# TensorE's near gather moved ahead of the spread scores and the turned probabilities

## What was changed

In TensorE's body the near gather of group i-1 is issued behind the scores and ahead of the spread scores and the turned probabilities; before, it was the last of the body. No instruction is added or taken away, and no other engine's code is touched.

```diff
                         def body(i, u, stages, number):
                             if stages[7]:
                                 sums(i - 7, (u - 7) % 2, (u - 7) % 8)
                             if stages[2]:
                                 scores(i - 2, u % 2, (u - 2) % 8, number(1))
+                            if stages[1]:
+                                gather(i - 1, (u - 1) % 8, (u - 1) % 2, number(0), number(2))
                             if stages[4]:
                                 spread(i - 4, u % 2)
                             if stages[6]:
                                 turn_prob(i - 6, u % 2)
-                            if stages[1]:
-                                gather(i - 1, (u - 1) % 8, (u - 1) % 2, number(0), number(2))
```

## What the kernel has to compute

```python
def agg(emb):
    a_input = jnp.concatenate([emb[head], emb[tail]], axis=-1)
    h = a_input @ fc_w.T + fc_b
    e = jnp.sum(h * rel_e, axis=-1)
    e = jnp.where(e > 0, e, LEAKY_SLOPE * e)
    m = jax.ops.segment_max(e, head, num_segments=N)
    ex = jnp.exp(e - m[head])
    denom = jax.ops.segment_sum(ex, head, num_segments=N)
    w = ex / denom[head]
    agg_emb = jax.ops.segment_sum(emb[tail] * w[:, None], head, num_segments=N)
    return agg_emb + emb
```

## Where the time went without the edit

| what | value |
|---|---|
| median of 3 runs | 5281.46 us (5279.55 to 5281.78) |
| the profiled execution | 5280.35 us, span 5278.5 us |
| TensorE matmul busy | 4301.4 us (81%) |
| TensorE weight loads busy | 3570.8 us (68%) |
| VectorE busy | 3791.4 us (72%) |
| ScalarE busy | 2366.2 us (45%) |
| GpSimd busy | 2794.7 us (53%) |
| ScalarE, prob from ps_p (line 1579), 816 times | 487.2 us, 597 ns each, idle before it 918.1 us |
| TensorE, near gather matmuls (line 1515), 8160 times | 1109.6 us, 283 ns each |

### One profiled run, no edit

The page is one execution under the profiler, slowest core; times in us unless marked ns, Lnnn a source line. Parts: engine busy times, 40 slices in busy tenths (PEclk is TensorE's granted clock), DMA queues, the critical chain, the costliest instruction groups (busy, mean ns, idle before and its releaser), DMA issues. The chain is left out here.

```text
span 5278.5 us, 199350 instructions
## 1 busy us (share of the span) xinstructions
PE 4301.4 (81%) x53516; PEld 3570.8 (68%) x53518; DVE 3791.4 (72%) x11123; ACT 2366.2 (45%) x5659; POOL 2794.7 (53%) x2835
## 2 busy tenths in 40 slices
PE   3666666629999999999859999999999668888884
PEld 0001111029999999999859999999999546666663
DVE  7988588547777777777767777777777645555555
ACT  6200000016666666666636666666666312222221
POOL 0055676535555555555335555555555157777774
PEclk7667888759999999999979999999999679998987
DMA  7999999935655555555356655556565133223222
GB/s 270 417 412 409 416 416 416 375 92 160 161 158 157 161 159 158 159 158 160 86 140 159 160 156 162 158 157 162 157 159 161 23 74 69 68 69 69 69 68 48
DMA packets 482570, 948.80 MB, mean 180 GB/s; under 512 B 139636, under 2 KB 288781, under 8 KB 433297
## 3 DMA queue, kind: packets, MB, share of 16 engines
q1 hardware_dynamic: 391041, 799.11, 46.1%
q0 software_dynamic: 90336, 147.90, 11.6%
q10 hardware_dynamic: 1072, 0.31, 0.0%
HBM read 930.99 MB, written 14.32 MB: 179 GB/s over the span
## 5 line engine op out<-in xcount | busy, mean ns | idle before, releaser
L1486 POOL DMA_INDIRECT rows<-tab_d,stage_idx x1632 | 1544.0, 946 | 1444.0 <-PE ps_g L1553 979.9
L1515 PE MATMUL ps_t<-tab,hot_near 128*128 x8160 | 1109.6, 283 | 13.4 <-DVE hot_near L1669 12.3
L1515 PEld LDWEIGHTS ps_t<-tab,hot_near 128*128 128x128 f32 x8160 | 982.5, 193 | 23.8 <-issue 14.3
L1860 POOL DMA_INDIRECT tab<-y_d,src_cols x768 | 732.3, 954 | 365.2 <-issue 304.9
L1553 PE MATMUL ps_g<-rows,prob 128*128 128x65 f32 x6528 | 837.5, 271 | 99.6 <-issue 99.6
L1579 ACT ACTIVATE prob<-ps_p 128x512 f32<-128x512 f32 x816 | 487.2, 597 | 918.1 <-PE ps_p L1532 738.3
L1553 PEld LDWEIGHTS ps_g<-rows,prob 128*128 128x128 f32 x6528 | 796.0, 192 | 117.3 <-issue 117.3
L595 PE MATMUL ps_gate<-ring,h_sb 128*1 128x512 f32 x3072 | 557.8, 811 | 386.8 <-DMA ring<-w_ih 188.7
L1642 DVE CUSTOM_DVE_ANT_0 masked<-lower,ps_s,m_old 128x512 f32<-128x512 bf16 x816 | 610.0, 748 | 175.9 <-DVE x_sum L1633 145.9
L1669 DVE TENSOR_SCALAR hot_near<-arena,node_code 128x640 f32<-128x640 bf16 x816 | 452.1, 554 | 231.0 <-issue 205.0
L1952 DVE TENSOR_SCALAR to_node<-wins_list,row_all 128x384 bf16<-128x384 bf16 x864 | 289.0, 339 | 457.2 <-PE ps_all L1901 440.8
(11 more groups left out here) (456 smaller groups left out, 6582.2 us busy)
## 6 DMA issues: line engine op xcount, KB each, us to landing
arena<-lo_d SPq DMA_DIRECT2D x816, 256.0 KB
ring<-w_ih SPq DMA_DIRECT2D x192, 1024.0 KB
ring<-w_hh SPq DMA_DIRECT2D x192, 1024.0 KB
arena<-code_d SPq DMA_DIRECT2D x816, 160.0 KB
arena<-list_lo_d SPq DMA_DIRECT2D x216, 128.0 KB
rows<-tab_d,stage_idx POOLq DMA_INDIRECT x1632
tab<-y_d,src_cols POOLq DMA_INDIRECT x768
rec_d<-arena,row_all POOLq DMA_INDIRECT x294
```

The lines of the kernel that those rows point to most:

```text
L1486: pool.indirect_dma_start(out=rows[:, h * 4 + g, k, :], out_offset=None, in_=tab_d[hop], in_offset=bass.IndirectOffsetOnAxis(ap=stage_idx[ ...
L1515: mm = pe.matmul(ps_t[:, k * TW:(k + 1) * TW], lhsT=hot_near[:, p, at0 + b, :], rhs=tab[:, ds(at + b, 1), 0:TW].rearrange("p a c -> p (a c)"),
L1860: pool.indirect_dma_start(out=rows[:, g, k].rearrange("p j c -> p (j c)"), out_offset=None, in_=y_d, in_offset=bass.IndirectOffsetOnAxis(a ...
```

## Forecast, written ahead of the run

TensorE was taken to bound the hops; the sums' stall of 680 us on 5281 us gave about 5960 us, and a little for a slower clock made it 5980 us, range 5850 to 6250.

## On the chip

The edit cost 23.9% of the run time.

The kernel takes 6540.35 us (median of 4 runs, 6537.82 to 6547.08) against 5280.51 us: ratio 1.2389, 95% interval 1.2368 to 1.2411. It is slower by 1260 us, 1.8 times the 700 us that was forecast.

What follows compares the result with a forecast made beforehand.

Steps and rivals of the forecast that it cites:

- The sums' wait for the prob copy: At the head of TensorE's body the sums' first load awaits ScalarE's copy: about 0.95 us per group, 680 us.
- The back edge hides one wait in eight: Where each loop of eight groups turns back, TensorE already idles 1.02 us, hiding the copy; 7 groups of 8 pay.
- The gather, moved up, "still finds its buffer copied out, if only by about 0.2 us": On TensorE the near gather, 0.85 us earlier, still finds its buffer copied out, by about 0.2 us: no time given back.
- The clock: If the hops' granted clock fell from 1.00 to 0.90: 280 us more, 6240 us; possible, not likeliest, a little counted.

Runs made afterwards that it cites:

- the early copy: Changed kernel with ScalarE's copy of the near gather from ps_t to rows moved to the front of its body, TensorE in the changed order: 6215.42 us.

## Review

### Why the prediction had the direction and a little over half of the size

The main cause is as forecast in kind: with the near gather ahead of them, the turned probabilities are TensorE's last work in a body, and what hangs on them (ScalarE's 0.60 us copy and all that ScalarE does after it) has nothing left to hide behind. The size missed because a second wait, the gather's, was put at nothing: it left TensorE's array idle for 342 us more than before, and it set the length of a group. With the turned probabilities alone put back ahead of the gather, and the gather still ahead of the spread scores, the kernel took 5290.8 us: 1250 of the 1260 us are this adjacency.

- **The sums' wait for the prob copy: right.** The forecast was 0.95 us in seven groups of eight, 680 us. The trace after has 0.94 us in a common group, and the idle time ahead of the sums' loads grew by 688 us over the kernel. Isolated, with ScalarE's copy of the gather moved ahead and the gather's loop written out, the whole kernel lost 651 us.
- **The back edge hides one wait in eight: right.** Ahead of the sums at the loop's back edge TensorE's loads idled 1.02 us before the change and 0.93 us after. The group behind the back edge idled 1.18 us instead of the common 0.94.
- **The gather, moved up, "still finds its buffer copied out, if only by about 0.2 us", and so waits for nothing: this step failed.** ScalarE's copy of the gather's buffer to rows does end 0.21 us before TensorE's array could begin the gather (1706.64 against the zero load at 1706.85). But the wait is made by TensorE's sequencer, the part of the engine that takes waits and register operations, and from the wait's end to the gather's first load there are 0.684 us, in which it does register work. Before the change the sequencer passed that wait 1.1 us ahead of the gather's first load, and the loads of the spread scores and the turned probabilities (0.82 us) covered the register work. After it, each stop at the sums takes that lead away, and the wait for the copy, which ends a chain of five ScalarE operations begun by the same turn, takes away what is left. The array idled 0.41 us a group, 342 us in all. Of this, ScalarE's order and the register work each have a share: with the copy moved to the front of ScalarE's body the idle time ahead of the gather fell from 366 to 170 us, and with the loop written out too, to 13 us. The Trainium skill, "TensorE: Matmul & The Clock Gate", in its introductory table, gives this engine a queue of 64 with weight loads pulled ahead of matmuls in flight; the rows agree as far as a load starts before the matmuls ahead of it have ended (before the change the gather's zero load starts at 1704.46 and the turn's matmuls end at 1704.73). The queue's depth no run here shows.
- **With that step a second chain became the longer one.** The forecast followed the turn to the sums, 3.39 + 0.95 = 4.34 us a group, and that chain is real: with the copy moved forward and the loop written out a common group took 4.30 us. The chain that bounds the changed kernel goes from the turn through ScalarE's prob, prob_t, alpha, acc and rows operations (1.78 us), the signal and register work (0.72), gather (1.2), spread (0.43) and turn (0.74): 4.9 us, the measured group, with the sums not in it. Without the 0.68 us of register work it would be 4.2 us, an estimate from the same pieces, and the shorter of the two. A run that moved the sums behind the gather, so that their prob copy was hidden, took 8766.9 us and not less: it put the sums into this chain. With ScalarE's copy moved forward as well, the same order took 5411.9 us.
- **The clock: named as a risk, and smaller than priced.** In the 800 us from 1500 us on the granted clock fell from 1.00 to 0.96. Most of the hops ran at the upper level (2.4 GHz); in short stretches it fell to the lower one (1.2 GHz), 99 times from the first sums to the last against 3 before the change, after groups with 0.94 and 0.41 us of idle time. Of 804 groups that the trace shows whole in the hops, 95 touch such a stretch and take 6.34 us on average, the other 709 take 4.91 us: 95 x 1.43 = 136 us. The forecast had up to 280 us for it and put 20 us into the number. The Trainium skill, "TensorE: Matmul & The Clock Gate", section "A second HAM failure mode: psum-queue depth-cycling", tells of another kernel in which frequent micro-idles between groups of matmuls made the clock gate oscillate. By that the clock would fall and rise again and again, and this trace agrees, with its dips through both hops; but with ScalarE's copy moved forward the micro-idles are as frequent (0.94 and 0.17 us in every group), and the clock fell 3 times, as before the change.
- **The sum.** The 709 full-speed groups took 4.914 us against 3.521 us before (back edges within both means): 816 x 1.393 = 1137 us, and 136 us of slow clock, 1273 us against 1260 measured. The forecast had 680 us for the first and 20 us for the second.

### What to carry to other kernels

When work is moved on an engine that is always busy, list for each wait of the new order what produced its signal and how long ago, and follow every consumer of the signal around to the same engine; the longest such ring sets the time, and it may pass through another engine's program order and not through the wait that catches the eye. Put the register work between a wait and the first step behind it into the ring as well: here 0.68 us of it decided which ring was the longer. Keep long work of the same engine directly behind the step whose result comes back through another engine. A wait in front of a loop or of computed addresses costs the register work behind it too, unless the sequencer arrives there well ahead of the array.

### What the runs showed of the hardware that was not expected

- The sequencer of TensorE saw ScalarE's signal 0.037 us after the copy's end, in the middle 90% of the groups, but the first load started 0.684 us after that; 0.443 us with the loop's operations left out.
- Small differences in idle time stood beside large ones in the clock. With 576 us of weight loads in 800 us the granted clock was 0.96, with 601 us (the early copy) 1.00, and with 587 us in the order with the sums behind the gather 0.65 (loads at the lower level take longer, so their 587 us hold less work). That order has idle pieces of 1.6 and 0.5 us in every group, the changed kernel 0.94 and 0.41, the one with the early copy 0.94 and 0.17. Which of these differences moves the clock no run isolates.
- The slow clock lengthens the pieces of a ring that TensorE runs: in the order with the sums behind the gather an estimated 5.7 us at full speed (the pieces of the changed kernel's ring and the sums' 0.84) stand against 7.9 us a group measured, and the sums' loads took 1.83 us instead of 0.97.
